# A two-layer decoder on one core: eight single PSUM banks in one pool, experts masked by a product, channels by halves, cross attention's mask added by VectorE, and a new order

**Profile.** How to read it: one execution, slowest core, us unless ns; L and a number is a source line. 1 busy time by engine, 2 the same in 40 slices (tenths; PEclk the granted TensorE clock), 3 DMA queues, 4 the chain that set the end, 5 groups by cost and what they waited for, 6 DMA issues and landing times.

```text
span 1065.1 us, 22467 instructions
## 1 busy us (share of the span) xinstructions
PE 938.6 (88%) x8641; PEld 647.1 (61%) x8641; DVE 731.9 (69%) x1783; ACT 671.4 (63%) x1749; POOL 226.6 (21%) x352
## 2 busy tenths in 40 slices
PE   6998889997887795998999889899889998789995
PEld 5995669975555453554554545575565555456784
DVE  6766666676788959675388597388775567536686
ACT  4557785567342462587777878838568668966532
POOL 0000110000335104432123211343133102040322
PEclk9999999999798677899899999999999989999998
DMA  3000000002000101012000100001001000000000
GB/s 98 2 2 1 2 1 1 2 2 74 16 11 11 34 2 34 25 36 94 7 1 2 40 6 2 2 23 43 14 18 25 1 2 6 1 1 1 6 11 11
DMA packets 15545, 17.79 MB, mean 17 GB/s; under 512 B 1424, under 2 KB 14352, under 8 KB 14608
## 3 DMA queue, kind: packets, MB, share of 16 engines
q1 hardware_dynamic: 15440, 16.36, 5.3%
HBM read 12.94 MB, written 3.41 MB: 15 GB/s over the span
## 4 chain that ended last, share of the span: by engine, by line
PE 61%; ACT 18%; DVE 14%; issue 4%; DMA 1%; SPq 1%; POOL 1%; ACTq 0%; POOLq 0%; DVEq 0%
PE ps_W L895 11%; ACT scores L1168 10%; PE ps_W L1100 6%; PE ps_PA L1055 5%; PE ps_W L912 5%; PE ps_T L929 5%; PE ps_T L1085 4%; PE ps_T L938 3%; PE ps_W L1032 3%; DVE least L1430 3%; ACT weightsT L1176 2%; PE ps_W L1039 2%; ACT scores L1197 2%; PE ps_T L867 2%; PE ps_W L909 2%
## 5 line engine op out<-in xcount | busy, mean ns | idle before, releaser
L1238 POOL TENSOR_TENSOR statistics<-statistics,minus_half 128x1 f32<-128x1 f32 x128 | 74.0, 579 | 767.7 <-DVE statistics L1330 767.2
L1197 ACT ACTIVATE scores<-ps_W 128x1024 f32<-128x1024 f32 x128 | 128.7, 1029 | 58.0 <-PE ps_W L1039 57.2
L1168 ACT ACTIVATE scores<-ps_W,least 128x128 f32<-128x128 f32 x512 | 140.9, 388 | 14.9 <-DVE least L1430 13.2
L929 PE MATMUL ps_T<-weights,scores 128*128 128x128 f32 x768 | 116.2, 288 | 24.1 <-ACT weightsT L1176 14.5
L1176 ACT COPY weightsT<-ps_T 128x512 f32<-128x512 f32 x192 | 106.0, 591 | 37.2 <-PE ps_T L929 33.0
L1395 DVE TENSOR_TENSOR k_by_head<-kT,weights 128x512 f32<-128x512 f32 x96 | 65.3, 692 | 82.9 <-PE ps_W L912 49.1
L929 PEld LDWEIGHTS ps_T<-weights,scores 128*128 128x128 f32 x768 | 88.2, 146 | 54.7 <-ACT weightsT L1176 23.5
L912 PE MATMUL ps_W<-k_by_head,qT 64*128 64x512 f32 x384 | 113.6, 663 | 3.7 <-ACTq L1173 3.6
L1157 ACT COPY positions<-ps_W 128x1024 f32<-128x1024 f32 x64 | 64.8, 1012 | 52.6 <-PE ps_W L895 52.6
L1168 ACT ACTIVATE scores<-scores,least 128x128 f32<-128x128 f32 x256 | 80.3, 394 | 16.2 <-DVE least L1430 16.0
L1430 DVE TENSOR_REDUCE least<-ps_W 128x8 f32<-128x1024 f32 x64 | 77.7, 1218 | 14.3 <-PE ps_W L912 13.1
(11 more groups left out here) (214 smaller groups left out, 1769.0 us busy)
## 6 DMA issues: line engine op xcount, KB each, us to landing
positions<-q_rows SPq DMA_DIRECT2D x72, 32.0 KB
positions<-in_experts SPq DMA_DIRECT2D x1, 2048.0 KB, 9.0
q_rows<-positions SPq DMA_DIRECT2D x8, 192.0 KB, 2.1
positions<-k_rows SPq DMA_DIRECT2D x48, 32.0 KB
positions<-in_weights SPq DMA_DIRECT2D x1, 1399.0 KB, 5.8
x<-in_x SPq DMA_DIRECT2D x8, 128.0 KB, 4.7
positions<-in_mask SPq DMA_DIRECT2D x8, 128.0 KB, 3.3
positions<-in_ctx SPq DMA_DIRECT2D x8, 128.0 KB, 2.1
```

The costliest lines, as they stand in the source:

```text
L929: last = pe.transpose(o[:, S * n:S * n + S], Sb[:, slot["S", (s, i)], c:c + S], ident)
L1168: ins = A(Sb[:, n, S * x:S * x + S], src[:, S * x:S * x + S], ACT.Exp, scale=-1.0, bias=least[:, n, x:x + 1])
L1197: A(Sb[:, slot["S", (s, i)]], W.tile(step)[:], ACT.Exp).then_inc(W.free_of(step), 1)
```

**Starting point.**

| | before |
|---|---|
| median of 3 runs | 1069.78 us (1068.81 to 1070.1) |
| profiled execution, its own time | 1066.9 us |
| span of its profile | 1065.1 us |
| PE (TensorE matmul) busy | 938.6 us, 88% |
| DVE (VectorE) busy | 731.9 us, 69% |
| ACT (ScalarE) busy | 671.4 us, 63% |
| POOL (GpSimd) busy | 226.6 us, 21% |
| mean granted TensorE clock | 0.941 |
| chain that ended last | PE 61%, ACT 18%, DVE 14%, issue 4% |

**Task.**

```
L  attention, 16 heads of 8, scores = QK + c2p(Q, rel_emb) + p2c(K, rel_emb)     -> x = norm(x + .)
R  retention with the context: (ctx x^T * decay) normalised per row              -> x = norm(x + .)
F  FP4-quantised gate/up/down feed-forward, width 352                            -> x = norm(x + .)
A  attention with 64 channels, one softmax per channel over k[c]*q[c], causal    -> x = norm(x + .)
X  cross attention with the context, 16 heads, sliding window and input mask     -> x = norm(x + .)
M  self attention, 16 heads                                                      -> x = norm(x + .)
E  top-1 of 4 groups x top-1 of 2 experts: y = prob * (relu(x w1 + b1) w2 + b2), 8 experts of 256,
   norm(x1 + y), then x = norm(x + .)
```

**Patch.**

- PSUM is one pool of eight single banks. A step that needs two banks takes two of them, and its halves are filled, evicted and freed one by one (position scores, scores of the attentions, the channel softmax "dots", gate and up).
- Cross attention's mask is added by DVE from PSUM into SBUF; it was added by two bf16 products with an identity per unit.
- Values lose their bias product; the bias is folded once into the row of the output projection. The router's bias is added by DVE instead of a product.
- Experts: each hidden tile gets a further bf16 product that adds -1e30 to the tokens of other experts before the relu, so that all 16 hidden blocks accumulate into one 128 x 128 tile. The output bias is a product over all 128 rows at the head of that accumulation. DVE scales once by the probability and adds the residual, where it combined eight experts one after the other.
- Stage A's channels: the two elements of a pair lie in the two halves of the partitions, so that the scans and splits run on 128 partitions of half the length.
- Epsilon is added on GpSimd instead of DVE.
- SKEW, HASTE and EARLY have other values, and so each engine's order is another.

```diff
-SLOTS = {"W": 2, "T": 3, "PA": 1, "XT": 4, "QT": 4, "KT": 4, "KX": 2, "V": 2, "S": 3, "ET": 2, "PT": 2,
+SLOTS = {"T": 8, "XT": 4, "QT": 4, "KT": 4, "KX": 2, "V": 2, "S": 3, "ET": 2, "PT": 2,
          "O": 3, "OT": 3, "CV": 2, "RES": 3, "RE": 2}
...
@@ -61,15 +61,15 @@
...
-SKEW = 13.2
-HASTE = [-18.2, -88.9, 83.5, -72.5, -147.3, -136.5, 190.6]
-EARLY = [[-6.7, 3.8, -19.7, 4.5, -28.3, 13.8, 25.9, -12.5],
-         [-228.9, 3.9, 10.2, -251.6, -52, 6.5, 107.2, 36.8],
-         [-62.3, 38.8, -2.7, -16.5, -1.5, 26.2, -50.1, 31.9],
-         [60.4, -6.9, -0.2, -21.6, -1.9, 41.6, -90.2, -104.8],
-         [-331.4, 39.5, 0.9, -134.7, -142.8, 98, 108.9, 180.9],
-         [-93.6, 82.2, -6, -314.3, -26, -20.7, 28.2, 196.1],
-         [-21.2, -5.6, 54.2, 44.2, 59.6, 62.3, 43.6, 55.2]]
+SKEW = 15.3
+HASTE = [-102.6, -359, 37.7, -59.2, -423, -69, 421.6]
+EARLY = [[-144.7, 99.6, -330.7, -25.7, -2.3, 14.4, 66.6, 1.9],
+         [-624.5, -250, -0.4, -195.1, -352.3, 252.6, 805.6, 33.3],
+         [-342.2, 61.2, 123.9, 391.3, -271.4, 91.3, -112.5, 264],
+         [-284.5, -270.3, -141.7, 45, 197.7, 308.7, -87.3, -567],
+         [-16.1, 23.9, 126.8, -418.2, -173.2, -401.8, -124.4, -53.6],
+         [-317.6, 99.2, -407.6, -1004.9, 383.5, 376.3, -85.9, 513.9],
+         [-166.8, 116.4, -15.5, 126.4, -5.4, -22.6, 956.8, 65.8]]
 
...
                 until("KX", (s, i), qk)
                 until("QT", (s, p), qk)
-                a = add("DVE", "L", "pc", i, 1.23, qk) if s == "L" else qk
-                m = add("DVE", s, "qk", i, 1.13, a)
                 for b in range(2):
+                    a = add("DVE", s, "pc", (i, b), 0.65, qk, *([("DVE", "X", "cm", j)] if s == "X" else [])) if s in "LX" else qk
+                    m = add("DVE", s, "qk", (i, b), 0.6, a)
                     e = add("ACT", s, "ex", (i, b), 1.17, m)
+                    until("T", (s, "qk", (i, b)), a if s in "LX" else e)
                     t = add("PE", s, "tr", (i, b), 0.44, e, takes=[("T", (s, "tr", (i, b)))] + ([("ET", (s, i))] if b == 0 else []))
                     c = add("ACT", s, "tr", (i, b), 0.48, t)
                     until("T", (s, "tr", (i, b)), c)
                     until("S", (s, i), t)
-                    if s != "L":
-                        until("W", (s, "qk", i), e)
-                if s == "L":
-                    until("W", (s, "qk", i), a)
...
@@ -532,17 +544,21 @@
             self.waited[at] = n
             yield sem, n
 
-    def emptied(self, pe, use):
-        return self.due(pe, self.free[self.order.slot[self.pool, use]], self.order.turn[self.pool, use])
+    def emptied(self, pe, use, probs_ready):
+        old = self.order.before[self.pool, use]
+        if old and self.by_exponential(old):
+            yield from probs_ready.due(pe, (old[0], "ex", old[2]))
+        elif old:
+            yield from self.due(pe, self.free_of(old), self.out[old])
 
...
@@ -875,10 +912,7 @@
                         for due in T.taken(pe, (s, "xT", i)):
                             pe.wait_ge(*due)
                         x = xT[:, slot["XT", (s, i // 2)], i % 2]
-                    row = wnames[s][4]
-                    last = mm(o[:, 0:D], lhsT=x, rhs=w(wnames[s][2]), start=True, stop=row is None)
-                    if row:
-                        last = mm(o[:, 0:D], lhsT=w("ones"), rhs=w(row), start=False, stop=True)
+                    last = mm(o[:, 0:D], lhsT=x, rhs=w(wnames[s][2]), start=True, stop=True)
                     last.then_inc(T.full_of(step), 1)
...
@@ -902,24 +938,17 @@
                     for due in sigs["kx_ready"].due(pe, (s, "kx", i)):
                         pe.wait_ge(*due)
                     if s == "L":
-                        for due in W.taken(pe, ("L", "pos", (j // OCT, 1, NC - 1)), ("L", "pos", (j // OCT, 1, NC - 2))):
+                        for due in T.taken(pe, max((x for x in in_act if x[0:2] == ("L", "pos") and x[2][0] == j // OCT), key=in_act.get)):
                             pe.wait_ge(*due)
 
                         for n, h in enumerate(local_heads(u)):
-                            mm(o[:, S * n:S * n + S], lhsT=posb[:, j % OCT, 0, h, :], rhs=ident, is_transpose=True,
+                            mm(o[n // 4][:, S * (n % 4):S * (n % 4) + S], lhsT=posb[:, j % OCT, 0, h, :], rhs=ident, is_transpose=True,
                                start=n % 4 == 0, stop=False, skip_group_check=True)
                     for b in range(2):
-                        last = mm(o[:, 512 * b:512 * b + 512], lhsT=qT[64 * b:64 * b + 64, slot["QT", (s, p)], j % 2, :],
+                        last = mm(o[b][:], lhsT=qT[64 * b:64 * b + 64, slot["QT", (s, p)], j % 2, :],
                                   rhs=KX[64 * b:64 * b + 64, slot["KX", (s, i)]].rearrange("p h k -> p (h k)"),
-                                  start=s != "L", stop=s != "X", skip_group_check=True)
-                    if s == "X":
-                        for due in sigs["cm_ready"].due(pe, ("X", "cm", j)):
-                            pe.wait_ge(*due)
-                        for b in range(2):
-                            last = mm(o[:, 512 * b:512 * b + 512], lhsT=ident16,
-                                      rhs=cmasks[:, j % 2, :].unsqueeze(1).to_broadcast([128, 4, S]),
-                                      start=False, stop=True, skip_group_check=True)
-                    last.then_inc(W.full_of(step), 1)
+                                  start=s != "L", stop=True, skip_group_check=True)
+                        last.then_inc(T.full_of(uses[b]), 1)
                 elif k == "tr":
                     i, b = i
...
@@ -1017,7 +1049,11 @@
                             for j in range(2):
                                 last = mm(o[:, C * j:C * j + C], lhsT=x[:, j], rhs=w("A_vT"), start=True, stop=True)
                         else:
-                            last = mm(o[:, 0:2 * S], lhsT=w("A_qkT" if k == "qk0" else "A_kqT"), rhs=pairs(x), start=True, stop=True)
+                            for m in range(2):
+                                for j in range(2):
+                                    last = mm(o[C * j:C * j + C, S * m:S * m + S], lhsT=w("A_qkT")[:, C * m:C * m + C], rhs=x[:, j],
+                                              start=True, stop=True, skip_group_check=True)
...
+                        e = f // 2
+                        mm(o[:, 0:2 * S], lhsT=byexpert[:, e, :], rhs=othersT[:, p % 2, :],
+                           start=False, stop=True, skip_group_check=True).then_inc(T.full_of(step), 1)
                     else:
                         p = i // 2
                         for due in T.taken(pe, *[(s, "h", NF * p + f) for f in range(NF)]):
                             pe.wait_ge(*due)
-                        for e in range(NE):
-                            for b in range(2):
-                                f = 2 * e + b
-                                last = mm(o[:, D * e:D * e + D], lhsT=HID[:, f, S * (i % 2):S * (i % 2) + S],
-                                          rhs=ew2[:, D * f:D * f + D], start=b == 0, stop=b == 1)
-                        last.then_inc(W.full_of(step), 1)
+                        mm(o[:, 0:D], lhsT=chosenT[:, p % 2, S * (i % 2):S * (i % 2) + S], rhs=w("E_b2"), start=True, stop=False)
+                        for f in range(NF):
+                            last = mm(o[:, 0:D], lhsT=HID[:, f, S * (i % 2):S * (i % 2) + S],
+                                      rhs=ew2[:, D * f:D * f + D], start=False, stop=f == NF - 1)
+                        last.then_inc(T.full_of(step), 1)
             loads2 = []
             for step in steps["PE"]:
...
                 elif k == "dots":
-                    for due in W.filled(act, step):
-                        act.wait_ge(*due)
-                    A(Sb[:, slot["S", (s, i)]], W.tile(step)[:], ACT.Exp).then_inc(W.free_of(step), 1)
-                    return
+                    i, b = i
+                    ins = A(Sb[:, slot["S", (s, i)], 512 * b:512 * b + 512], o[:], ACT.Exp)
                 elif k == "rt":
                     for due in sigs["logits_ready"].due(act, step):
                         act.wait_ge(*due)
                     A(lexp, ldiff, ACT.Exp).then_inc(sigs["lexp_ready"].next(step), 1)
                     return
...
@@ -1235,6 +1264,7 @@
                     for due in sigs["var_ready"].due(pool, (s, "y" if k == "root2" else "oP", i)):
                         pool.wait_ge(*due)
                     n = SLOTS["RES"] + slot["RE", i] if s == "E" else slot["RES", (s, i)]
+                    link(nc.gpsimd.tensor_tensor(st[:, n, 8:9], st[:, n, 7:8], small[:], ALU.add))
                     nc.gpsimd.tensor_tensor(st[:, n, 9:10], st[:, n, 8:9], halves[:], ALU.pow).then_inc(sigs["rstd_ready"].next(step), 1)
...
             def statistics(res, n, key):
                 link(v.bn_stats(st[:, n, 0:6], res))
-                link(v.bn_aggr(st[:, n, 6:8], st[:, n, 0:6]))
```

(110 more changed lines are left out.)

403 lines of the change are left out of this document (206 added, 197 removed).

**Predicted.** The prediction took TensorE to set the time: 1069.8 us less 13 (TensorE's work), 2.5 (last block's chain) and 15 (banks and new order) gives about 1039 us, expected between 1008 and 1064.

**Outcome.** The edit saved 5.9% of the run time.

The changed kernel takes 1005.13 us (median of 4 runs, 1002.33 to 1007.72), beside 1069.3 us for the kernel before (1062.65 to 1070.1). The ratio is 0.9412, 95% interval 0.9367 to 0.9458: 64 us less, twice the 31 us that were forecast, and just under the range of 1008 to 1064 us.

What follows compares the result with a forecast made beforehand.

Steps and rivals of the forecast that it cites:

- banks that come free earlier, any bank for any use, and the new order: Cross attention's banks come free after the mask addition, not the exponential; any free bank serves any use; with new order, 15 us less.
- the two thinnest slices: Two mid-kernel slices, TensorE busy 40 and 41 of 53.25 us, clock 0.72 and 0.75; their 26 us idle sized the 15 us.
- TensorE's own work: Masks (20.0 us) and value bias rows (6.7 and 6.4 us) go, experts gain 20.0 us: about 13 us less of TensorE.
- TensorE sets the time: Over the whole kernel, TensorE's work was taken as the limit; nearly everywhere it is busy 44 us or more per slice.
- VectorE's relief: VectorE loses combining (some 39 us) and statistics (19.7 us), gains cross attention's mask addition (38.8 us): some 20 us lighter.
- The last block's 2.5 us: In the last block, seven fewer combining instructions of 0.35 us end the chain 2.5 us sooner.
- The way to end slower: Split ScalarE evictions and cross attention's addition before its row minimum delay scores and lower the clock: about 1085 us; slower, chance 0.10.

**Why the prediction was wrong.**

**The main cause: one pool of single banks.** The new instructions, held near the old order with the banks still divided into four for wide uses, three for single ones and one for the accumulator, took 1087.2 us, 2% (22 us) more than the kernel before. The same with one pool took 1034.9 us, 52 us less. Given the experts' sum a bank of the wide group, as it had before, the divided kernel took 1073.6 us, and the pool is worth 39 us over that. With divided banks no order helped: 1087, 1088 and, with one searched for them, 1081 us. Seven banks in one pool took 1040.3 us, so it is the sharing that pays. The trace shows the wait that went: TensorE's products waited for 24.5 us until ScalarE had emptied a bank of transposed attention weights, for 24 to 27 us in every kernel with divided banks, for 6.1 us in the pooled kernel near the old order, and for 4.2 us after. That wait alone is not the 52 us. Between the two profiled executions with and without the division (46 us), 12 us were idle time, 17 us the half clock, and 16 us stood in TensorE's busy time, as its pauses fell from 214 to 161.

**The second cause: the new order, which needs the pool.** Once the banks were one pool, going from a near-old order to the new one gave another 30 us (1034.9 to 1005.1). With divided banks it gave none. The steps add up: 22 us lost by the new instructions with divided banks, 52 won by the pool and 30 by the order make 60 us, from 1064.9 us, which was the median of the kernel before beside these runs.

**The failed step: 15 us for "banks that come free earlier, any bank for any use, and the new order".** The mechanism was named, in passing, and its size was far too small. From the new instructions with divided banks near the old order to the kernel after, pool and order brought 82 us (68 us if the experts' sum keeps its wide banks). Counted from the kernel before to the kernel after, what isn't in the changed products is 10.2 us of idle, 11.8 us of half-clock excess and some 20 us in products that did not change, about 42 us together: nearly three times the 15. I had sized it by the idle time of the two thinnest slices. The gain came mostly elsewhere, in short pauses all over the kernel: those of up to 3 us fell from 94 to 57 us, and all pauses from 214 to 128. Busy time itself held part of what a pause costs: a product before a pause cost 326 ns, any other 103 ns. In the two cold slices the granted clock only rose from 0.75 and 0.72 to 0.84 and 0.77. The page "TensorE: Matmul & The Clock Gate" of the Trainium skill, section "A second HAM failure mode: psum-queue depth-cycling", tells of a kernel in which short idling between groups of matmuls, as PSUM banks are cycled through, makes the clock fall and rise again. This case's traces agree in that the clock falls and rises many times: 14 times before (127 us at half clock in all), 19 times with divided banks near the new order (164 us), 13 times after (107 us). TensorE's busy time at half clock was 94, 119 and 71 us. That the short pauses are what makes it fall is argued and not shown alone.

**TensorE's own work: near in size, wrong in worth.** I forecast 13 us less by the masks, the value rows and the experts' added products, and 19 us came in all the changed products. Each part was a third to a half too large (masks 14.9 and not 20.0 us, value rows 9.0 and not 13.1, experts +13.4 and not +20), since a group's busy time overlaps with its neighbours'; the router's bias and stage A's channels, which I had left out, gave 3.5 us each, and the experts' sum with its bias 3.2 us where I had it even. But I took them for time one to one. The kernel before, with the mask products and value rows simply left out, took 1063.5 us, a ratio of 0.9991 (0.9964 to 1.0018): nothing. In the kernel after, the same products put back cost 12.7 us. So "TensorE sets the time" did not hold before, at 88% busy, where it was kept waiting; after, also at 88%, it holds for two thirds. In neither run was the order made anew, and neither undid the experts' added products.

**VectorE's relief: more than forecast, and not shown to matter.** It lost 43 us and not 20, as the scans and splits also halved, which I had named but not counted. No run undid it by itself. The divided kernel had that relief (701 us busy) and was slower than before, so by itself it brought nothing there.

**The last block's 2.5 us: it came, and a little more.** I forecast that the last block ends 2.5 us sooner for seven additions less. TensorE's last products of y and VectorE's first instructions on them, before and then after (start, duration):

```profile
1049.13 3.84 PE L1100 MATMUL ps_W<-positions 128*128 128x128 f32 x32
1053.08 3.05 DVE L1619 SCALAR_TENSOR_TENSOR residual<-ps_W,combine,residual 128x128 f32<-128x128 f32 x8 [0.19 <-PE ps_W L1100]
```
```profile
991.16 3.74 PE L1135 MATMUL ps_T<-positions 128*128 128x128 f32 x32
994.93 0.35 DVE L1656 SCALAR_TENSOR_TENSOR residual<-ps_T,probability,positions 128x128 f32<-128x128 f32 x1
```

From VectorE's first instruction on the last y to the end of the span it is 12.0 us before and 8.5 us after, 3.5 us less. Of these 2.7 are the combining itself (3.05 to 0.35 us), although GpSimd took on 0.2 us per norm.

**The way to end slower did not come.** Halved evictions made ScalarE busier (128.7 to 135.8 us for the exponentials of stage A, 64.8 to 75.0 us for the position scores), and the mask's addition stands ahead of the minimum. Yet ScalarE's wait for that minimum in the exponentials fell from 29.2 to 20.3 us, in this line of the kernel after:

```profile
ACT scores L1201 <- DVE least L1464: 20.3, 26, 4.5
```

**What stays open.** Sharing was tried alone, with halves that are filled and freed one by one on both sides; a pool without such halves, or the old instructions in one pool, wasn't. So it isn't shown why the new instructions lose 22 us with divided banks: 14 us go with the bank that the experts' sum took, and 8 stay unexplained. The two orders "near" another are not those orders exactly: TensorE's steps stand one to two places away on average, out of 1343. What the mask's move to VectorE is worth by itself wasn't tried. What still ends TensorE's idle time is stage A's rows, which come through DRAM; the line of the kernel after:

```profile
PE ps_T L1068 <- DMA positions<-in_ones_rows: 20.0, 3, 9.1
```

It was 6.5 us once before, so part of the gain was given back there; TensorE's pauses of more than 3 us grew by 30 us in all.

**What to carry to other kernels.**

When an engine is 88% busy and yet 20 us of its work left out bring nothing, look for what it waits on between bursts: here TensorE waited 24.5 us, in 31 short pauses, for the eviction of its own transposes, which says that single banks were short. Before tuning an order or cutting products, try one pool of the smallest unit for all uses, with each unit freed by itself; here the order paid only after that, and the cut products weren't seen to pay before it. An estimate of such a change should count all short pauses over the kernel, with the durations of the products that stand before them, and not the idle time of the worst stretch.

This kernel also carries a model of its own schedule, which can be run before anything is measured. Its schedule ends at 997.9 us for the kernel before, 1002.9 for the new instructions with divided banks near the old order, 969.4 for the same in one pool, and 919.8 for the kernel after. It has the sign of every step: 5 us lost, 33 won by the pool and 50 by the order, where 22, 52 and 30 were measured. Such a model, built into the kernel, is a better place to size a new order than the thinnest slices of the profile.

**What the runs showed of the hardware that was not expected.**

- Work taken from TensorE came back as waiting and as half clock: with 20.0 us less work in the kernel before, busy time at half clock rose from 94 to 111 us, and idle time by 7.0 us; the mean granted clock had a median of 0.932 over 10 executions, where the kernel before had 0.942 over 13. The reverse is not shown: with 19.5 us of work added to the kernel after, half-clock busy time was 65 us for 71 and idle time 5.1 us less, in one execution each, and the mean clocks of the two kernels' executions overlap (0.943 to 0.953, and 0.941 to 0.951).
- 64 records of 128 columns, each into one half of the output partitions, took 4.8 us at full clock, where 32 records of 256 columns over all partitions took 8.3 us: the same number of columns in 58% of the time.
- A bf16 product of 256 columns behind an fp32 one cost 141 ns, and the fp32 ones cost 18 ns less per record than before (about 247 to 228), so that the 128 new products cost 13.4 us in all.
